# A mixture-of-experts tail: two of seven token blocks computed with every expert instead of in sorted tiles

## What was changed

Only blocks 0 to 4 go by sorted tiles now, in one round of 25 tiles (13 pairs). Blocks 5 and 6 are not scattered. Their 448 tokens are columns of a dense product with all eight experts: each chunk is 128 of the 8 x 256 hidden features. In the first product a further matmul adds a large negative number to the hidden features of every expert that a token did not choose, so that the relu makes them zero; the second product sums over all experts, and the expert's second bias comes in by the same choices. Block 5's chunks are issued between the tile pairs, two to a pair; block 6's follow the last tile. The tile work inside the last attention block starts one pair earlier, the row normalisation of block 5 comes behind a copy of tile columns on ScalarE, the scaling of tiles moves from ScalarE to VectorE, and the last normalisation runs in three parts: block 5, blocks 0 to 4, block 6.

```diff
-ROUND_BLOCKS = [range(0, 5), range(5, NB)]
+ROUND_BLOCKS = [range(0, 5)]
+DENSE = range(5, NB)
 NR = len(ROUND_BLOCKS)
 PARTS = [slice(r.start * GW, r.stop * GW) for r in ROUND_BLOCKS]
+ENDS = [PARTS[0]] + [slice(j * GW, (j + 1) * GW) for j in DENSE]
+FINAL = [1, 0, 2]
...
-FIRST_TURN = 9
+FIRST_TURN = 8
...
+        b2e = sb("b2e", [E, PIECES, D], BF16)
+        sel = w1g[0:E].rearrange("p c f -> p (c f)").bitcast(BF16)[:, 0:E * D].rearrange("p (e m) -> p e m", m=D)
+        xhl = QL[:, 0:2 * BLK].rearrange("p (b t) -> p b t", t=BLK)
+        hot_t = QL[0:E, 2 * BLK:4 * BLK].bitcast(BF16).rearrange("p (b t) -> p b t", t=BLK)
+        hot_s = QL[0:E, 4 * BLK:6 * BLK].bitcast(BF16).rearrange("p (b t) -> p b t", t=BLK)
+        yacc = KHL[:].bitcast(F32)[:, 0:2 * BLK].rearrange("p (b t) -> p b t", t=BLK)
...
+        def chunk_at(b, c):
+
+            banks_ = [pS[:, 3], pR[:, 2]] if b == 0 else [pS[:, 3], pR[:, 2], pS[:, 0], pS[:, 2]]
+            return banks_[c % len(banks_)][:, 0:BLK]
+
+        def chunk_kept(c):
+
+            return ex[:, c % (2 * NE) // 2, c % 2]
+
+        def dense_at(b):
+
+            return (pR[:, 0] if b == 0 else pR[:, 1])[:, 0:BLK]
...
-            for t in range(2):
-                scatter_results(t)
-            scatter_rows(last - 1)
-            for t in range(2, 14):
-                scatter_results(t)
-            scatter_rows(last)
-            for t in range(14, NTILE):
+            for t in range(NTILE):
...
-                    if j and p == 9:
+                    if j and j < LAST_BLOCK and p == 9:
                         h2_rows(j - 1)
...
+                        if p == 9:
+                            h2_rows(j - 1)
...
-            def take_pair(n):
-
-                act.wait_ge(s_Y, n + 1)
-                for q, t in enumerate(TP[n]):
-                    nc.scalar.activation(xtile[:, t, 0:D], outputs_at(n)[:, q * D:(q + 1) * D], ACT.Copy,
-                                         scale=xtile[:, t, D + 1:D + 2]).then_inc(s_yv, 1)
...
+            def keep_chunk(b, c):
+
+                n = b * CHUNKS + c
+                act.wait_ge(s_chunk, n + 1)
+                if n < 2 * NE:
+                    act.wait_ge(s_es, PAIRS)
+                else:
+                    act.wait_ge(s_dense, (n - 2 * NE) // 4 + 1)
+                nc.scalar.activation(chunk_kept(n), chunk_at(b, c), ACT.Relu,
+                                     bias=eb1s[:, c:c + 1]).then_inc(s_kept, 1)
+
...
+            relus(TURNED - 2)
             gate_exp(last - 1)
             take_columns(TURNED)
-            relus(TURNED - 2)
             for n in range(TURNED - 1, len(TP)):
                 relus(n)
-                if n == 8:
+                if n == TURNED + 4:
                     copy_columns(last)
...
+                if n >= TURNED:
+                    for k in range(FC):
+                        keep_chunk(0, (n - TURNED) * FC + k)
+                if n + 2 < len(TP):
...
+            take_dense(0)
+            for c in range(CHUNKS):
+                keep_chunk(1, c)
+                if c == 3:
...
+            take_dense(1)
...
+            def turn_columns(b):
+
+                j = DENSE[b]
+                pe.wait_ge(s_lo, j + 1)
+                pe.wait_ge(s_lm, j + 1)
+                for w in range(GW):
+                    i = pe.transpose(pM[:, 0:BLK // 2].bitcast(F16)[:, w * ROWS:(w + 1) * ROWS],
+                                     halves[:, j * GW + w, 0:D2], ident16[0:ROWS, 0:ROWS])
+                i.then_inc(s_x16, 1)
+
...
+            def dense_chunk(b, c):
+
+                n = b * CHUNKS + c
+                if c == 0:
+                    pe.wait_ge(s_xhl, b + 1)
+                    pe.wait_ge(s_hott, 2 * (b + 1))
+                if b == 0 and c == 1:
+                    pe.wait_ge(s_yv, TP[TURNED - 3].stop)
+                    pe.wait_ge(s_xt, TURNED)
+                if b == 1 and c == 2:
+                    pe.wait_ge(s_relu, FC * NTILE)
+                if b == 1 and c == 3:
+                    pe.wait_ge(s_xt, len(TP))
+                if n >= 2 and not (b == 1 and c in (2, 3)):
+                    pe.wait_ge(s_kept, n - 1 if n < CHUNKS + 2 else n - 3)
+                e, k = divmod(c, FC)
+                o = chunk_at(b, c)
+                for r in KEYS:
+                    MM(o[r], sel[:, e], hot_t[:, b], start=True, stop=False)
+                for w1_of in (ew1h, ew1l):
+                    for r in KEYS:
+                        i = MM(o[r], w1_of[:, e, k * 128 + r.start:k * 128 + r.stop], xhl[:, b],
+                               start=False, stop=(w1_of is ew1l))
+                i.then_inc(s_chunk, 1)
+
+            def dense_outputs(b, m):
+
+                o = dense_at(b)
+                if m == 0:
+                    if b == 0:
+                        pe.wait_ge(s_att, NB)
+                        pe.wait_ge(ld_b2e, 16 * E)
+                    else:
+                        pe.wait_ge(s_yv, NTILE)
+                    for k in range(PIECES):
+                        MM(o[0:D], b2e[:, k], hot_s[:, b], start=(k == 0), stop=False)
+                first = b * CHUNKS + m * 2 * FC
+                pe.wait_ge(s_kept, first + 2 * FC)
+                for k in range(FC):
+                    for h, r in enumerate(KEYS):
+                        i = MM(o[r], ew2[:, FC * (2 * m + h) + k], chunk_kept(first + FC * h + k),
+                               start=(m == 0 and k == 0 and h == 1), stop=(m == E // 2 - 1 and k == FC - 1))
+                i.then_inc(s_dense, 1)
+
+            def rows_back(b):
+
+                pe.wait_ge(s_yacc, b + 1)
+                if b:
+                    pe.wait_ge(s_y, b)
+                else:
+                    pe.wait_ge(s_cntc, 1)
+                for w in range(GW):
+                    i = MM(pA[:, w], yacc[:, b, w * ROWS:(w + 1) * ROWS], packed_at("stack"), start=True, stop=True)
+                i.then_inc(s_yb, 1)
 
...
                 if j and p == (10 if j == last else 9):
                     post_cols(j - 1)
-                if j == last and p == 11:
+                if j == last and p == LAST:
                     post_gate(j - 1)
                 values(g)
                 if 0 < j < last and p == LAST:
                     post_gate(j - 1)
 
-            positions(last - 1, False)
             pe.wait_ge(s_exp, PAIRS)
             turn_pair(TURNED)
             experts[TURNED] = pair_experts(TURNED)
...
+            for n in range(TURNED - 1, len(TP)):
+                hidden_pair(n, experts[n])
+                if n == TURNED - 1:
+                    turn_columns(0)
+                if n == TURNED:
                     post_sums(last)
-                if n == 8:
+                if n == TURNED + 4:
                     post_cols(last)
-                if n == 9:
+                if n == TURNED + 5:
                     post_gate(last)
-                if n == 10:
-                    positions(last, False)
-                    round_counts(1)
-                if n == 14:
-                    queue_bases()
-                if n != SECOND:
-                    outputs_pair(n - 1, experts.pop(n - 1))
-                if n == SECOND - 1:
-                    outputs_pair(n, experts.pop(n))
-                    turn_pair(n + 1)
-                    experts[n + 1] = pair_experts(n + 1)
-                if n + 2 < len(TP) and n + 2 != SECOND:
+                if n == TURNED + 6:
+                    turn_columns(1)
+                if n == TURNED + 7:
+                    turn_choices(1)
+                if n >= TURNED:
+                    e = n - TURNED
+                    if e % 2 == 0 and e:
+                        dense_outputs(0, e // 2 - 1)
+                    for k in range(FC):
+                        dense_chunk(0, e * FC + k)
+                outputs_pair(n - 1, experts.pop(n - 1))
+                if n + 2 < len(TP):
                     turn_pair(n + 2)
                     experts[n + 2] = pair_experts(n + 2)
+                if n == TURNED - 1:
+                    turn_choices(0)
+            outputs_pair(len(TP) - 1, experts.pop(len(TP) - 1))
+            queue_bases()
+            dense_outputs(0, E // 2 - 1)
+            for m in range(E // 2):
+                for c in range(2 * FC):
+                    dense_chunk(1, m * 2 * FC + c)
+                if m == 1:
+                    rows_back(0)
+                if m:
+                    dense_outputs(1, m - 1)
+            dense_outputs(1, E // 2 - 1)
+            rows_back(1)
...
+                step(V_.tensor_scalar(sel, packed_at("ident", E)[:, 0:E].unsqueeze(2).broadcast_to([E, E, D]), -1.0, MASK,
+                                     ALU.add, ALU.mult))
...
+                if j in DENSE:
+                    dve.sem_inc(s_hot, 1)
+                    return
...
+            def take_rows(b):
+
+                blk = ENDS[b + 1]
+                dve.wait_ge(s_yb, b + 1)
```

(207 more changed lines are left out.)

47 lines of the change are left out of this document (22 added, 25 removed).

## What the kernel has to compute

```python
h = tokenize(x)                        # 3136 tokens x 64, three copies of each
f = l2norm(h)
h = layernorm(h + l2norm(0.8 * f + 0.2 * softmax(f @ f.T) @ f))
logits = h @ gate_w + gate_b           # 8 experts
idx = argmax(softmax(logits)); prb = softmax(logits)[idx]
pos = rank of the token in its expert's queue; kept = pos < CAP
y = (relu(h @ w1[idx] + b1[idx]) @ w2[idx] + b2[idx]) * prb * kept   # 64 -> 256 -> 64
h = layernorm(h + y)
```

## The kernel as it stood

| | us |
|---|---|
| median of 3 runs (lowest to highest) | 378.68 (376.85 to 379.16) |
| the profiled execution, its own time | 379.66 |
| its span in the trace | 377.8 |
| TensorE matmul busy | 295.3 (78%) |
| VectorE busy | 264.7 (70%) |
| ScalarE busy | 175.8 (47%) |
| GpSimd busy | 130.5 (35%) |

### One profiled run, no edit

One profiled execution on the slowest core, in us unless ns is written; L12 is line 12 of the kernel. 1 busy time (PEld: TensorE's weight loads), 2 busy tenths in 40 slices (PEclk: granted clock), 3 DMA queues, 4 the chain that ended last, 5 costly groups with the idle time before them and its releaser, 6 DMA issues.

```text
span 377.8 us, 6328 instructions
## 1 busy us (share of the span) xinstructions
PE 295.3 (78%) x1991; PEld 197.1 (52%) x1991; DVE 264.7 (70%) x705; ACT 175.8 (47%) x372; POOL 130.5 (35%) x139
## 2 busy tenths in 40 slices
PE   3799555389999999999999998958959993599100
PEld 3559415276654554555546555425758782488000
DVE  2792487698989999998998988962470260176695
ACT  1452023336557656466565663552345540586100
POOL 3410000028135213536335264342346237466300
PEclk9997556579999999999999999968555555555555
DMA  7690000019900000000000000121000001220136
GB/s 197 162 160 2 0 0 3 1 45 417 420 11 3 0 2 3 13 3 10 5 0 14 0 12 8 32 44 30 11 18 14 8 10 37 40 72 11 34 91 164
DMA packets 14394, 19.87 MB, mean 53 GB/s; under 512 B 9996, under 2 KB 11609, under 8 KB 13466
## 3 DMA queue, kind: packets, MB, share of 16 engines
q1 hardware_dynamic: 11318, 14.88, 13.6%
q10 hardware_dynamic: 900, 2.95, 3.0%
q0 software_dynamic: 2144, 1.64, 1.6%
HBM read 7.02 MB, written 12.79 MB: 52 GB/s over the span
## 4 chain that ended last, share of the span: by engine, by line
PE 33%; DVE 32%; issue 6%; another core or an unknown queue 5%; ACT 4%; POOL 1%; DVEq 0%; ACTq 0%; POOLq 0%
DVE esum L1601 13%; PE pR L1148 9%; PE pR L1042 4%; PE pS L1025 2%; PE pS L1023 2%; DVE big L1727 2%; PE pS L1132 1%; PE pR L1146 1%; PE pS L1133 1%; PE pR L1077 1%; ACT ex L760 1%; PE pR L1046 1%; PE pR L1060 1%; PE pR L1063 1%
## 5 line engine op out<-in xcount | busy, mean ns | idle before, releaser
L1601 DVE TENSOR_TENSOR esum<-esum,ex 128x896 f32<-128x896 f32 x77 | 85.9, 1115 | 6.5 <-ACT ex L760 2.0
L1042 PE MATMUL pR<-ex,V 128*64 128x448 f32 x336 | 82.5, 551 | 0.1
L760 ACT ACTIVATE ex<-pS 128x896 f32<-128x896 f32 (+1 forms) x63 | 55.3, 887 | 31.2 <-PE pS L1025 30.1
L638 POOL DMA_INDIRECT results<-xtile x39 | 40.5, 1038 | 36.7 <-ACT xtile L840 14.0
L1023 PE MATMUL pS<-QH,KHL 128*64 128x448 f16 x237 | 47.0, 358 | 0.2 <-issue 0.2
L1025 PE MATMUL pS<-QL,KHL 128*64 128x448 f16 x237 | 46.9, 356 | 0.0
L630 POOL DMA_INDIRECT records<-record,slot x28 | 32.8, 1170 | 37.7 <-DVE record L1545 17.0
L1148 PE MATMUL pR<-ew,hm 128*128 x156 | 42.5, 426 | 0.0
L585 POOL TENSOR_TENSOR ps_small<-ps_small,half_neg 112x4 f32<-112x4 f32 x12 | 19.9, 1659 | 58.8 <-DVE ps_small L1475 35.9
L1148 PEld LDWEIGHTS pR<-ew,hm 128*128 128x128 f32 x156 | 35.2, 314 | 2.4
L760 ACT ACTIVATE ex<-pR 128x896 f32<-128x896 f32 (+1 forms) x28 | 24.9, 890 | 16.3 <-PE pR L1025 15.3
(11 more groups left out here) (278 smaller groups left out, 543.8 us busy)
## 6 DMA issues: line engine op xcount, KB each, us to landing
records<-xtile SPq DMA_DIRECT2D x7, 1155.0 KB, 12.9
ew<-in_L_ffn_w SPq DMA_DIRECT2D x3, 512.0 KB, 8.0
xtile<-records SPq DMA_DIRECT2D x39, 33.0 KB, 1.8
img<-in_x SPq DMA_DIRECT2D x6, 196.0 KB
img<-in_x ACTq DMA_DIRECT2D x6, 196.0 KB
out_h<-big SPq DMA_DIRECT2D x6, 140.0 KB
out_h<-big ACTq DMA_DIRECT2D x6, 140.0 KB
results<-xtile POOLq DMA_INDIRECT x39
```

What stands on the lines that cost most here:

```text
L638: nc.gpsimd.indirect_dma_start(results[r], bass.IndirectOffsetOnAxis(xtile[:, t, D:D + 1].bitcast(U32), 0), xtile[:, t, 0:D], None, bounds ...
L760: nc.scalar.activation(o, i, ACT.Exp, scale=1.0 / (SPLIT * SPLIT)).then_inc(s_exp, 1)
L1042: i = MM(pR[t * D:(t + 1) * D, 0, 0:BLK], tile_values(2 * p + t), ex[:, g % NE, t], start=(p == 0), stop=(p == LAST - t))
L1601: i = V_.tensor_tensor(total, total, ex[:, g % NE], ALU.add)
```

## Forecast, written ahead of the run

TensorE paces the expert tail, so the clock decides: at full clock VectorE's finishes, about 36 us behind the gathered rows, end near 347 us; with half-clock mixed steps about 368. Between these, predicted 355 us, range 341 to 374.

## Timing with the edit

The kernel now needs 3.8% more time.

| | before | after |
|---|---|---|
| median, us | 378.8 | 396.3 |
| median of the executions that the ratio compares, us | 378.0 | 391.4 |
| ratio to before (95% interval) | | 1.038 (1.031 to 1.045) |
| profiled execution, span, us | 377.8 | 406.9 |

The kernel became slower by 3.8%. All its executions spread from 389 to 409 us, but for a single one of 1545.9 us that stays unexplained (without it the median of 396.3 is 396.0). The profiled one took 408.8 us, so the trace tells where the time lies, and sizes are taken from medians.

A forecast was written before the change was run, and what follows sets the result against it.

The forecast's parts named there:

- What is removed: Expert tail: seven pairs of the second round, 24 us, and the hole with its edges, about 13 us, go.
- A shorter stall of the last attention block: End of the attention: tile columns no longer queue behind the normalised rows, which should give about 4 us.
- The price of a chunk: Dense product: three pairs of half-width 448-column matmuls per chunk, 3 x 0.19 = 0.57 us at full clock.
- long streams of 448 columns: Expert stage: they bring the full clock back for much of it, not at once; hence 355 us.
- The mixed steps: Eight steps after the attention: some 4.6 us each at full clock, tiles ending near 306; 7.2 us each at half clock.
- The finish: End of the kernel: VectorE's order of the three finishes, about 36 us behind the gathered rows, sets the end.
- The slower end that was named: Clock 0.50 to the end: eight 7.2 us steps, 33 us dense, some 22 us finishing, 382 us; slower by over 1%: 0.08.
- the prediction's sum at full clock: Whole kernel: mixed steps 4.6 us, tiles ending near 306, finishes about 36 us behind gathered rows: about 347 us.

## Review

### Why the prediction was wrong

The prediction was 355 us, faster; measured were 396.3 against 378.8 us, or 391.4 against 378.0 us in the executions that the ratio of 1.038 compares. Two things made the kernel slower, and each of them undone alone brings it back to about the time before. The choice matmuls, which shut out the experts that a token did not choose, read only 8 of the 128 rows: with the choice over 128 rows, 120 of them with zero weights, the kernel took 380.4 us, 11.0 less than 391.4. ScalarE's square for block 5's last normalisation stands in its program behind all of block 6's relus: with the square, and the output copies beside it, moved forward, it took 381.9 us in the compared executions, 9.5 less. With both it took 372.3 us, 1.6% faster than before (interval 0.6 to 2.6%).

Step by step:

- What is removed. Seven pairs of the second round and the hole before it were priced at 37 us. The trace after has neither; in the trace before they are 13.1 + 27.2 us. This step held.
- A shorter stall of the last attention block, priced at 4 us. It gave nothing: the copy that ends the attention starts at 269.2 us in the trace after and at 266.8 in the one before. What took its place was not tried.
- The price of a chunk, three pairs of 0.19 us, 0.57 us at full clock. This step failed: with the eight-row choice it is 0.80 us, and 1.40 us at half clock where twice 0.57 is 1.14. Each change between 8 and 128 rows adds some 0.12 us, twice a chunk; with 128 rows throughout the chunk is 0.57 us, as forecast. Over 32 chunks at full clock that is 32 x 0.23 = 7 us. The Trainium skill says that a change of the array's tiling mode "drains the TensorE" (TensorEngine Tiling (Array Packing), Key Properties); the 0.12 us at each change of shape would fit that, and no run here shows that it is this drain.
- That long streams of 448 columns bring back the clock "for much of the stage". This step failed too. From 330 to 359 us of the trace after TensorE always had a matmul in flight, and the granted clock was 0.50, the 1.2 GHz level; block 6 with block 5's last quarter took 35.9 us, where 15 us were forecast for a block at full clock. With the wide choice the clock in that stretch is 1.00, and it takes 20.3 us; without any choice the clock is 1.00 too. So it is the narrow choice among the matmuls, and not a lack of work, that goes with the low clock; why the chip lowers it there was not tried. That trace is of an execution of 408.8 us with a mean clock of 0.81; executions of 389 to 394 us had 0.84 to 0.85, so the low clock lasted less long in them, and no trace of one was kept. The Trainium skill has it that "activity releases the throttle" (TensorE: Matmul & The Clock Gate, What's actually happening); by that alone this stretch should have run at full clock, and here the measurement decides.
- The mixed steps, a tile pair with two chunks, 4.6 us each at full clock and 7.2 at half. In the trace after they took 52.1 / 8 = 6.5 us, between the two; with the wide choice 39.8 / 8 = 5.0 us at a mean clock of 0.92. That 4.6 came near is luck: it comes out as 3.48 + 2 x 0.57, a tile pair priced at half clock and two chunks at full clock, without its share of the second product. At full clock throughout, with that share, the same prices make about 3.6 us (an estimate: 3.48 / 2 + 2 x 0.57 + 1.5 / 2).
- The finish, 36 us "behind the gathered rows" and so beside block 6's product. This step failed: VectorE's order was read, ScalarE's was not. In the trace after VectorE first stood 11.8 us for block 5's rows, which TensorE turns back between block 6's slow chunks; it had centred them by 350.4 us, and from 352 us it stood 15.2 us until ScalarE had worked off block 6. The finish of blocks 0 to 4 then ran behind all products, 40.7 us where the kernel before has 27.1.
- The slower end that was named, 382 us with the clock at 0.50 to the end, had the low clock right, for part of the stage. It counted 22 us of finish behind the last product, and there are 40.7.

These two causes explain why the kernel became slower, not the whole miss. With both removed, and the clock at 1.00 from 284 to 330 us, the time is 372 us, and the prediction's sum at full clock was 347. By the trace of that kernel, some 13 us of this lie ahead of the finish: block 5's rows reach VectorE at 324.4 us, where the sum has its finish begin at 347 - 36 = 311. The mixed steps start at about 278 us where some 269 were counted on, because the tile pair and the turning of columns between the attention's end and the first chunk were put at nothing. Another 9 us lie behind it: from there to the end of the span it takes 45.2 us instead of 36, with VectorE busy for nearly all of the first 38.6. This remainder was read from the traces only, and the other parts of the change (the earlier tile work, the scaling on VectorE, the order of the normalisations) were not run alone.

### What to carry to other kernels

Before a matmul with few contraction rows is put among full ones, price the change of shape on both sides of it and look at the granted clock; filling the few rows up to 128 with zero weights cost one memset here and, alone, took 11 us off. When work of one engine is moved under another's, read the program order of every engine in the chain, also of the one that only squares or copies. And a stage that is always busy by the trace may still run at half clock: check the clock of that stretch before pricing more work into it.

### What the runs showed of the hardware that was not expected

- A pair of half-width 448-column matmuls with 8 rows, between pairs with 128 rows, takes 0.30 to 0.31 us at full clock; with 128 rows 0.19 us. The pairs behind it lose as much: 0.50 instead of 0.38 us for two.
- With those eight-row matmuls as a third of a chunk's matmuls, 29 us without a gap ran at a granted clock of 0.50; with 128 rows the same matmuls ran at 1.00.
- The clock changed several times in one execution (in the trace after it is 0.50 from 272 to 296 us, 1.00 from 300 to 312, 0.50 from 316 to 320 and 1.00 from 324 to 328) and not alike in each: the kernel after spread over 20 us between executions, with mean clocks of 0.81 to 0.85; the one with the wide choice spread over 4 us.
